# Attention by quarters of the queries, with the later token work placed between its units

### Which function is being tuned?

```python
# token stage: h, one row of 64 for each token
full_geo = concat([fourier_table[ids], visit_table[ids]])
geo_delta = (full_geo @ w_proj.T) * valid
gate = 0.2 * sigmoid(concat([emb, geo_delta]) @ w_gate.T + b_gate) * valid
h = emb + gate * geo_delta
x = (h - mean(h)) / sqrt(var(h) + eps)
# attention of 4096 x 4096, width 64
f = l2norm(x)
attn = softmax(f @ f.T)
y = l2norm(0.8 * f + 0.2 * (attn @ f))
h = h + y
...
```

### Which lines change?

The 128 units are ordered in six segments of one quarter of the queries (1024) each: quarter 0 with keys 0 to 15, quarter 1 with keys 0 to 23, quarter 2 with all 32, quarter 0 with keys 16 to 31, quarter 1 with keys 24 to 31, quarter 3 with all. The tiles 16 to 31 form two token groups of 8, each cut into steps that stand ahead of single units, from unit 5 and from unit 30 on; TensorE, ScalarE and VectorE take the steps at different units. The scores of a unit are always issued three units ahead, across segments too. Each segment has two accumulator banks: 0 and 1, or 2 and 3 (`ACC`); they are copied out a unit or more into the next segment, and for segments 3 and 4 added to what stands there. Units near steps or ends of a segment are written out; the others stay in loops.

```diff
-    GROUPS = [(0, GT), (GT, 2 * GT), (2 * GT, NT)]
+    GROUPS = [(i * GT, (i + 1) * GT) for i in range(NT // GT)]
...
-        SEGMENTS = [(0, 0, 4), (0, 4, STEPS // U), (1, 0, STEPS // U)]
-        BEFORE = [(0, 1), (2,), ()]
...
+        SEGMENTS = [(0, 0, NP), (1, 0, NP + GT), (2, 0, NT), (0, NP, NT), (1, NP + GT, NT), (3, 0, NT)]
+        BASE = [sum(j1 - j0 for _, j0, j1 in SEGMENTS[:k]) for k in range(len(SEGMENTS))]
+        UNITS = [(quarter, j) for quarter, j0, j1 in SEGMENTS for j in range(j0, j1)]
+        COPIED = (0, 1, 2, 5)
+        ACC = (0, 0, 0, 2, 0, 2)
+
+        def units(eng, k, alone, many):
+
+            quarter, j0, j1 = SEGMENTS[k]
+            first = j1 - j0 if j1 - j0 <= 2 * U or k < 2 else 3 * GT if k == 2 else U
+            for i in range(first):
+                alone(BASE[k] + i)
+            if first < j1 - j0:
+                with eng.Fori(first // U, (j1 - j0) // U - 1) as it:
+                    many(it)
+                for i in range(j1 - j0 - U, j1 - j0):
+                    alone(BASE[k] + i)
+
+        CHAINS = {2: 5, 3: 30}
...
+        def chain_pe(pe, n):
+
+            for g, n0 in CHAINS.items():
+                step = n - n0
+                if step in (0, 1):
+                    i = 2 * g + step
+                    if step == 0:
+                        pe.wait_ge(sem(f"gathered{g}"), 16 * 3 * GT)
+                    pe.wait_ge(sem("geoT_ready"), 2 * g)
+                    pe.wait_ge(sem(f"fT_out{step}"), (3 * g + 1 - step) // 2)
+                    for k in range(4):
+                        t = 4 * i + k
+                        last = pe.transpose(ps[0:GEO, 2 + step, k * P:(k + 1) * P], geo_raw[t // NP][:, t % NP, :],
+                                            ident[:, :])
+                    last.then_inc(sem("geo_transposed"), 1)
+                elif step in (3, 4):
+                    pe.wait_ge(sem("geoT_ready"), 2 * g + step - 2)
+                    for k in range(4):
+                        last = pe.matmul(ps[:, step - 1, k * C:(k + 1) * C], geoT[:, step - 3, k * P:(k + 1) * P],
+                                         wprojT[:, :], start=True, stop=True)
+                    last.then_inc(sem("geo_projected"), 1)
+                elif step in (18, 19, 21):
+                    m = (18, 19, 21).index(step)
+                    pe.wait_ge(sem("f_split"), g + 1)
...
+        def chain_act(act, n):
+
+            for g, n0 in CHAINS.items():
+                step = n - n0
...
+                elif step == 10:
+                    act.wait_ge(sem("glogit_ready"), g + 1)
+                    act.activation(gate[:, ts], glogit[:, ts], ACT.Exp, scale=-1.0).then_inc(sem("gate_exp"), 1)
+                elif step == 13:
+                    act.wait_ge(sem("ln_centred"), g + 1)
+                    act.activation(sq[:, ts, :], xc[:, ts, :], ACT.Square).then_inc(sem("ln_squared"), 1)
+                elif step == 16:
+                    act.wait_ge(sem("ln_var"), g + 1)
+                    act.activation(s[:, 5:8:2, ts], s[:, 4:8:2, ts], ACT.Sqrt).then_inc(sem("ln_root"), 1)
...
+        def chain_dve(dve, ch, n):
+
+            for g, n0 in CHAINS.items():
+                step = n - n0
+                if step in (6, 7):
+                    taken_dve(dve, 2 * g + step - 6, step - 4)
+                if step == 7:
+                    gate_products(dve, ch, g)
+                elif step == 8:
+                    gate_logits(dve, ch, g)
+                elif step == 10:
+                    gate_dve(dve, ch, g)
+                elif step == 11:
+                    centre_dve(dve, ch, g)
+                elif step == 14:
+                    spread_dve(dve, ch, g)
+                elif step == 17:
+                    norms_dve(dve, ch, g)
+                elif step == 18:
+                    feats_dve(dve, ch, g)
+                elif step in (21, 22, 24):
+                    m = (21, 22, 24).index(step)
+                    if (3 * g + m) % 2:
+                        chain_out(dve, g, m)
...
+            def take(k):
+                quarter = SEGMENTS[k][0]
+                dve.wait_ge(sem("att_done"), k + 1)
+                for c in range(2):
+                    dst = attT[:, quarter * SLOT + c * BANK:quarter * SLOT + (c + 1) * BANK]
+                    if k not in COPIED:
+                        if c == 0:
+                            dve.wait_ge(sem("att_out_act"), quarter + 1)
+                            dve.wait_ge(sem("att_out_dve"), k)
+                        last = dve.tensor_tensor(dst, dst, ps[:, ACC[k] + c, :], ALU.add)
+                    elif c:
+                        last = dve.tensor_copy(dst, ps[:, ACC[k] + c, :])
+                last.then_inc(sem("att_out_dve"), 1)
+
+            for k, (quarter, j0, j1) in enumerate(SEGMENTS):
+
+                def alone(n):
+                    if k and n == BASE[k] + (1 if ACC[k] == ACC[k - 1] else U - 1):
+                        take(k - 1)
+                    chain_dve(dve, ch, n)
+                    split(n, n % U, n // 2)
...
+                def alone(n):
+                    chain_pe(pe, n)
+                    if n + 3 < len(UNITS):
+                        if n + 3 in (BASE[1] + NP, BASE[2] + NP + GT):
+                            known(NP + GT if k < 2 else NT)
+                        pe.wait_ge(sem("exp_done"), n + 2)
+                        scores((n + 3) % 2, *UNITS[n + 3])
+                    if n == BASE[k]:
+                        clear(k)
+                    pe.wait_ge(sem("e_split"), n + 1)
+                    weigh(k, n % U, UNITS[n][1])
...
+            pe.wait_ge(sem("exp_done"), len(UNITS))
+            pe.wait_ge(sem("att_out_act"), 3)
+            pe.wait_ge(sem("att_out_dve"), 5)
             for t in range(NT):
-                if t == NP:
-                    pe.wait_ge(sem("att_out_act"), 2)
                 if t == NP + GT:
-                    pe.wait_ge(sem("att_out_dve"), 2)
+                    pe.wait_ge(sem("att_out_act"), 4)
+                    pe.wait_ge(sem("att_out_dve"), 6)
```

More of the change, by code:

```diff
@@ L271, in tower @@
         SLOT = HALF // 2
-        STEPS = 2 * NT
         U = 4
-        SEGMENTS = [(0, 0, 4), (0, 4, STEPS // U), (1, 0, STEPS // U)]
-        BEFORE = [(0, 1), (2,), ()]
[L278 to L284, removed]
+        SEGMENTS = [(0, 0, NP), (1, 0, NP + GT), (2, 0, NT), (0, NP, NT), (1, NP + GT, NT), (3, 0, NT)]
[14 more added lines that the diff above has]
+        CHAINS = {2: 5, 3: 30}
         SPLITS = [(A_hl, C), (M_hh, 0), (M_ll, 2 * C)]
@@ L311, in geo_act, with taken_dve @@
             act.activation(geoT[:, g % 2, :], ps[0:GEO, 4 + g % 2, :], ACT.Copy).then_inc(sem("geoT_ready"), 1)
[L313 to L317, removed]
+        def taken_dve(dve, i, bank):
+            ts = slice(4 * i, 4 * i + 4)
+            dve.wait_ge(sem("geo_projected"), i + 1)
+            dve.tensor_tensor(gate_in[:, ts, EMB:], ps[:, bank, 0:4 * C].rearrange("p (t c) -> p t c", t=4),
                               bc(valid[:, ts], C), ALU.mult).then_inc(sem("geo_taken"), 1)
@@ L341, in tokens_act, with gate_products @@
                     fT_out(act, i)
[L343 to L346, removed]
+        def gate_products(dve, ch, g):
+            ts = slice(*GROUPS[g])
             dve.wait_ge(sem("geo_taken"), ts.stop // 4)
@@ L351, in tokens_dve, with gate_logits, gate_dve @@
             ch(dve.tensor_tensor(prod[:, 0:n, :], gate_in[:, ts, :], row(gate_w[:, :], n), ALU.mult))
-            ch(dve.tensor_reduce(glogit[:, ts], prod[:, 0:n, :], AX.X, ALU.add))
+        def gate_logits(dve, ch, g):
+            ts = slice(*GROUPS[g])
+            ch(dve.tensor_reduce(glogit[:, ts], prod[:, 0:ts.stop - ts.start, :], AX.X, ALU.add))
             dve.tensor_scalar(glogit[:, ts], glogit[:, ts], gate_b[:, :], None, ALU.add).then_inc(sem("glogit_ready"), 1)
+        def gate_dve(dve, ch, g):
+            ts = slice(*GROUPS[g])
             dve.wait_ge(sem("gate_exp"), g + 1)
@@ L360, in tokens_dve, with centre_dve @@
             ch(dve.tensor_tensor(h[:, ts, :], xc[:, ts, :], gate_in[:, ts, 0:EMB], ALU.add))
+        def centre_dve(dve, ch, g):
+            ts, s = slice(*GROUPS[g]), st[0]
             ch(dve.tensor_reduce(s[:, 0, ts], h[:, ts, :], AX.X, ALU.add))
@@ L364, in tokens_dve, with spread_dve @@
             dve.tensor_tensor(xc[:, ts, :], h[:, ts, :], bc(s[:, 1, ts], C), ALU.subtract).then_inc(sem("ln_centred"), 1)
+        def spread_dve(dve, ch, g):
+            ts, s = slice(*GROUPS[g]), st[0]
             dve.wait_ge(sem("ln_squared"), g + 1)
@@ L367, in tokens_dve, with norms_dve @@
             dve.tensor_scalar(s[:, 4, ts], s[:, 6, ts], 1.0 / C, LN_EPS, ALU.mult, ALU.add).then_inc(sem("ln_var"), 1)
+        def norms_dve(dve, ch, g):
+            ts, s = slice(*GROUPS[g]), st[0]
             dve.wait_ge(sem("ln_root"), g + 1)
@@ L374, in tokens_dve, with feats_dve @@
```

(167 more changed lines are left out.)

### Where does the old version spend its time?

One profiled execution on the slowest core, in us unless ns is written; L12 is line 12 of the kernel. 1 busy time (PEld: TensorE's weight loads), 2 busy tenths in 40 slices (PEclk: granted clock), 3 DMA queues, 4 the chain that ended last, 5 costly groups with the idle time before them and its releaser, 6 DMA issues.

```text
span 968.2 us, 12749 instructions
## 1 busy us (share of the span) xinstructions
PE 707.3 (73%) x3749; PEld 416.8 (43%) x3749; DVE 745.3 (77%) x1157; ACT 552.4 (57%) x1253; POOL 304.7 (31%) x319
## 2 busy tenths in 40 slices
PE   0243941999899996389999999999646160286998
PEld 0232431444344444256676666667335130233443
DVE  0225927888688888769999999999687699967797
ACT  0133813988688884278788878778342267255200
POOL 7777850000000001033535645544302615340000
PEclk9985965999999998689999999999867575587999
DMA  2232210000000000100000000000000000000001
GB/s 23 23 21 24 16 13 0 0 0 0 1 0 0 0 0 2 43 1 1 2 0 0 0 0 0 0 0 2 1 0 1 0 0 0 0 1 1 0 18 27
DMA packets 18333, 5.26 MB, mean 5 GB/s; under 512 B 16352, under 2 KB 17280, under 8 KB 18304
## 3 DMA queue, kind: packets, MB, share of 16 engines
q0 software_dynamic: 3072, 2.50, 3.0%
q1 hardware_dynamic: 15232, 2.41, 1.4%
HBM read 3.84 MB, written 1.05 MB: 5 GB/s over the span
## 4 chain that ended last, share of the span: by engine, by line
PE 53%; DVE 20%; POOL 12%; issue 9%; ACT 5%; DVEq 0%; DMA 0%; ACTq 0%; POOLq 0%
POOL R L1989 10%; PE ps L547 9%; PE ps L1371 5%; PE ps L539 5%; PE ps L540 5%; PE ps L782 4%; PE ps L803 4%; PE ps L758 3%; PE ps L823 3%; PE ps L784 2%; PE ps L1231 2%; ACT R L915 2%; PE ps L1226 1%; PE ps L848 1%; DVE xc L1156 1%
## 5 line engine op out<-in xcount | busy, mean ns | idle before, releaser
L503 DVE TENSOR_TENSOR R<-R 128x1024 f16<-128x1024 f32 x128 | 156.8, 1225 | 36.3 <-ACT R L474 33.9
L915 ACT ACTIVATE R<-ps,R 128x128 f32<-128x128 f32 x512 | 146.7, 381 | 13.2 <-PE ps L803 8.6
L547 PE MATMUL ps<-R,F 128*128 128x512 f16 x512 | 130.8, 379 | 2.5 <-DVE R L503 2.5
L474 ACT ACTIVATE R<-ps 128x1024 f32<-128x1024 f32 x128 | 129.5, 1022 | 0.0
L539 PE MATMUL ps<-R 128*128 128x512 f16 x256 | 97.9, 382 | 5.4 <-ACT R L474 4.3
L540 PE MATMUL ps<-R 128*128 128x512 f16 x256 | 97.7, 381 | 0.0
L999 DVE COPY R<-ps 128x512 f32<-128x512 f32 x128 | 87.6, 685 | 7.0 <-PE ps L803 6.1
L782 PE MATMUL ps<-KZ,qs 128*128 128x512 f32 x256 | 92.7, 445 | 0.1
L989 DVE TENSOR_REDUCE R<-ps 128x4 f32<-128x512 f32 x128 | 87.2, 682 | 6.7 <-PE ps L784 5.6
L803 PE MATMUL ps<-ident,R 128*128 128x128 f32 x512 | 77.6, 274 | 7.1 <-DVE R L999 7.1
L472 ACT ACTIVATE R<-ps 128x1024 f16<-128x1024 f32 x64 | 65.5, 1024 | 29.0 <-PE ps L540 28.7
(11 more groups left out here) (338 smaller groups left out, 1524.9 us busy)
## 6 DMA issues: line engine op xcount, KB each, us to landing
out_dram<-h SPq DMA_DIRECT2D x3, 256.0 KB, 2.3
R<-L_tok_fourier_table_dram,idx POOLq DMA_INDIRECT x32, 3.3
R<-in_L_ffn_wq_dram SPq DMA_DIRECT2D x32, 1.0 KB
R<-n_L_tok_visit_table_dram,idx POOLq DMA_INDIRECT x32, 3.0
R<-in_L_tok_emb_table_dram,idx POOLq DMA_INDIRECT x32, 3.2
F<-in_L_ffn_Wd_dram SPq DMA_DIRECT2D x2, 256.0 KB
R<-in_L_ffn_fc_w_dram SPq DMA_DIRECT2D x16, 1.0 KB
cols<-in_L_ffn_fc_b_dram SPq DMA_DIRECT2D x16, 0.1 KB
```

The source lines that it names most:

```text
L474: act.activation(e32[:, u, :].rearrange("p (b n) -> p b n", b=2), s_in, ACT.Exp, scale=1.0 / FSCALE ** 2, accum_out=racc[:, bass.ds(it * ( ...
L503: dve.tensor_tensor(el[:, u, :], e32[:, u, :], eh[:, u, :], ALU.subtract)\
L547: pe.matmul(ps[:, 2 * slot + c, :], F4[:, bass.ds(j, 1), C:3 * C].rearrange("p t c -> p (t c)"), part[:, u, c * BANK:(c + 1) * BANK], star ...
L915: last = act.activation(Pb[:, e, g * P:(g + 1) * P], ps[:, e, g * P:(g + 1) * P], ACT.Exp, bias=negmax[:, e, g:g + 1])
```

### What were the times without the change?

| what | value |
|---|---|
| median of three runs | 971.04 us (970.86 to 972.4) |
| the profiled execution | 970.01 us, its span 968.2 us |
| busy over the span | TensorE 73%, VectorE 77%, ScalarE 57%, GpSimd 31% |
| VectorE, low part of a unit (L503) | 128 times, 1225 ns each |
| VectorE, high part, every second unit (L501) | 64 times, 686 ns each |
| ScalarE, exponential of a unit (L474) | 128 times, 1022 ns each |
| ScalarE, high part, every second unit (L472) | 64 times, 1024 ns each |
| TensorE, 90 to 190 us, L424 waits for the doubled f of ScalarE (L338) | 20.9 us, once |
| TensorE, 90 to 190 us, L401 waits for the gathers | 9.6 us, once |
| TensorE, 236 to 262 us (between the halves), all waits | 3.6 us |
| TensorE transposes of raw rows (L401), all 32 | 7.0 us busy, 36.9 to 139.2 us |
| TensorE transposes of f (L424), all 96 | 9.5 us busy |

### What was predicted before the run?

TensorE is busy throughout steady attention and VectorE has little room. Of 53 us not units, 53 - 17 - 6 - 6 = 24 saved, less 3 for waits, plus 1 at the end: 22 us, so 949 us, 939 to 959 8 times in 10.

### What happened to the run time?

The kernel now needs 3.2% less time.

The changed kernel takes 939.42 us, the median of four runs (938.4 to 944.33), against 971.49 for the kernel before, measured beside it: a ratio of 0.968, with a 95% interval from 0.9661 to 0.97. The profiled executions have spans of 936.2 and 968.2 us. The chances were on faster and the time lies inside the range by 0.4 us, but the gain is 32 us where 22 were forecast.

What follows compares the result with a forecast made beforehand.

Steps and rivals of the forecast that it cites:

- The gap that goes away: In attention, some 53 us of the exponentials' 272.6 us are not units, which would take 219; units would run through it.
- a wait for the gathers: At the third token group in attention, TensorE waits 10 us for gathered data; part of the 53 us.
- the third token group's chain at a lowered clock: In attention, TensorE goes through this chain for 37 us at a clock of 0.61 and 0.60; part of the 53 us.
- the change of halves: In attention, the switch between halves takes some 3 us more of the 53 us.
- the bare units: In attention, 128 units at 1.71 us each would take 219 us.
- VectorE's excess: Under the chains, VectorE's token work and its waits beyond the 9 us that some 50 units absorb: 17 us lost.
- 3 for waits: In the sum, some 3 us lost to waits of one engine on another's step.
- TensorE's 6 us: TensorE's own transposes and projections of the token work add about 6 us, partly under VectorE's stalls.
- VectorE's own work: VectorE's token work for 16 tiles: 17 us of big steps plus small ones paid twice, 2 x 3, is 23 us.
- Copying out six segments and clearing their banks: In attention, copying out six segments instead of two and clearing a bank just taken add about 6 us.
- The end: At the end, three quarters of the result are turned without waiting for the last copy: 1 us saved.
- the clock did go to 0.50: Rival: steps stall engines until TensorE's clock falls to 0.60; 50 us return, about 998 us; chance of slower 0.04.

### Why was the prediction right in direction and 10 us short?

**The gap that goes away: right.** The prediction took 53 us of the attention for something else than units: a wait for the gathers, the third token group's chain at a lowered clock, and the change of halves. ScalarE's exponentials, one for each unit, ran from 95.5 to 368.1 us, against 219 us for 128 units of 1.71 us, and with the later token work left out altogether the exponentials span 223.5 us, near the 219 that the forecast took for the bare units.

**The main cause of the gain is that the units run on under the later token work.** With the two later groups worked off while the units stand still, and all else as changed, the kernel takes 962.3 us instead of 939.4: that is 22.9 of the 32 us. A group of 8 tiles costs 21.2 us as a stop and 10.3 us when its steps are spread over 25 units. The other 8 to 9 us come with the rest of the change and were not taken apart. What the trace of the kernel with the stops shows of them: the wait of 9.6 us for the gathers is gone there as well, because only eight tiles are needed at unit 5 and the last eight at unit 30, so are the 3.6 us of waits at the change of halves, and attention starts earlier. The alternating banks are a small part: with one pair of banks throughout the kernel takes 943.9 us, 4.5 more, of which the traces place 2.5 in attention.

**The step that failed: VectorE's excess, a term of 17 us and 3 for waits, was set too high, and TensorE's 6 us were added to it.** The excess is what of VectorE's token work the forecast found no room for under the units. What the token work costs between the units is 21.6 us: 8.8 for TensorE's transposes and projections (926.6 us with them alone, 917.8 without any token work), and 12.8 for VectorE and ScalarE together. The forecast had 6 and 20. The two errors have opposite signs, so that its 26 us in all stood nearer to the 21.6 than its parts did; that is luck. VectorE's own work was sized well, 23 us forecast and 24.6 in the groups of the trace. Its room was not: the forecast counted 0.19 us for each of 50 units, 9 us, and left out that VectorE also gains room while TensorE is at its own token work, by which the exponentials span 8.3 us more. With both there is room for some 17 us, and 7 to 8 of the 24.6 are left as stalls. This account of the room is argued; the waits in the trace fit it, as TensorE waits 7.8 us for VectorE under the two chains. What an experiment shows is its edge: two instructions in each chain done twice, 4.9 us more on VectorE, made the kernel 4.7 us slower, so under those steps no room is left.

**A cost that the forecast did not have: table loads of ScalarE.** The square root in each chain stands among exponentials and needs its table loaded and then the other one again, 1.28 us each time. With an exponential in its place the kernel takes 935.5 us, 3.9 less. In the traces TensorE then loses two waits of 1.7 and 1.8 us and waits 1.4 us longer for VectorE, so 2 to 4 us is what the loads are worth. VectorE's share was overrated by that much more than the sum says.

**Smaller terms.** Copying out six segments and clearing their banks was given 6 us; without token work the attention stands 4.5 us above the bare units, so it was about 4. The start was not in the forecast. Four matmuls that clear the banks, 1.86 us, stood ahead of the first scores and now stand behind them. The first exponential starts 2.4 us earlier in the changed kernel's trace, but some 0.8 us of this is chance: the clock came up sooner in that execution. From 90 to 92 and from 92 to 94 us, before:

```profile
90.00:92.00 2.00, 1.17 (x5) 0.43 (x4) 0.69 (x1) 1.82 (x3) 1.43 (x2) 0.50 0.30 26
92.00:94.00 2.00, 2.00 (x6) 0.69 (x5) 0.00 (x0) 0.00 (x0) 1.65 (x2) 0.50 0.22 17
```

the changed kernel:

```profile
90.00:92.00 2.00, 1.13 (x7) 0.42 (x6) 0.69 (x1) 1.97 (x3) 1.58 (x2) 0.91 0.30 29
92.00:94.00 2.00, 1.03 (x5) 0.29 (x3) 0.00 (x0) 1.79 (x2) 1.51 (x2) 1.00 0.21 16
```

and the changed kernel without later token work, whose start is the same:

```profile
90.00:92.00 2.00, 1.12 (x4) 0.43 (x4) 0.69 (x1) 1.78 (x3) 1.39 (x3) 0.50 0.28 27
92.00:94.00 2.00, 2.00 (x6) 0.59 (x4) 0.00 (x0) 1.14 (x2) 1.69 (x2) 0.50 0.18 14
```

In this one and four more kernels made from the changed one, whose clock was still 0.50 from 92 to 94 us, the first exponential starts at 93.8 to 94.1 us, 1.4 to 1.7 earlier than before. With the units standing still under the chains the clock came up early too, and it starts at 92.9. The end brought 0.4 us where 1 was expected. By the spans: 251 us forecast for attention and 244.0 measured, 7 us, and 2.4 us at the start; with the 0.6 too much at the end this is 9 of the 10 us that the forecast was short.

With the units standing still, the clock did go to 0.50, the level of 1.2 GHz, after TensorE had nothing to do from about 107.5 us on. The Trainium skill, page "TensorE: Matmul & The Clock Gate", Part 1, says that the throttled state is the default and that activity releases it. The traces agree: the clock was 0.60 in the old chain, where TensorE was busy 13.85 of 37 us, and 1.00 once the units ran again.

### What carries over to other kernels?

A chain of small steps that wait for one another can be cut up and put between the units of a loop that keeps one engine busy; here a group of 8 tiles cost 10.3 us so, instead of 21.2 as a stop. Its price was set by VectorE at some steps and by ScalarE's loads at others, so work the sum out by engine and by step, and ask before adding the engines' charges whether one of them gains room while another is the bound. Before the next such move, look for functions that force ScalarE to change tables, and for waits at the loop's seams. Order the units so that those whose data are late come late: here the 9.6 us wait for the gathers went away even with the units standing still under the chains, though what the order is worth by itself was not measured.

### What did the runs show of the hardware that was not expected?

A change of table and back is short here. ScalarE and TensorE in the changed kernel, from 134 us (start, duration):

```profile
134.44 0.20 ACT L600 ACTIVATION_READ_ACCUMULATOR R<-ps 128x1 f32 x1
...
134.66 1.28 ACT L522 ACT_TABLE_LOAD   x1
...
135.96 0.22 ACT L522 ACTIVATE st<-st 128x16 f32<-128x16 f32 x1
...
136.19 1.28 ACT L600 ACT_TABLE_LOAD   x1
...
137.49 1.02 ACT L600 ACTIVATE R<-ps 128x1024 f32<-128x1024 f32 x1
...
138.66 0.39 PE L702 MATMUL ps<-R 128*128 128x512 f16 x1 [1.73 <-ACT R L600]
```

From the end of the last read of the accumulator, 134.64, to the next exponential, 137.49, are 2.85 us for two loads and the square root. TensorE then waits 1.73 us for the exponential; for the rest it had scores and weighing ahead to do. The Trainium skill, page "ScalarE: Activation LUTs", section "What ACT_TABLE_LOAD costs", gives about 1283 ns for a load and about 1380 ns for a drain with each change. The load agrees with the 1.28 us of the trace; a drain of that length does not show between these rows, and the measurement decides.
